# The job of a slot is placed between the scores and the sums of an attention kernel's slot

### Which function is being tuned?

```python
x = x + conv3x3(group_norm(x), w_conv) + b_conv
t = to_tokens(x)                                    # 1024 tokens of 128
h = layer_norm(t)
q = products_of_cosines(h + theta)                  # queries = keys = values, 16 heads of 8
ctx = softmax(q @ q.T / sqrt(8)) @ q                # scores, exp, sums
x1 = layer_norm(h + ctx @ w_comb.T + b_comb)
f = relu((cos(x1[..., :8]) * cos(ry)) @ w1.T + b1) @ w2.T + b2
t = t + layer_norm(x1 + f)
n = layer_norm(t)
t = t + top2_mixture(n, softmax(n @ w_router + b_router), w_expert, b_expert)
```

### Which lines change?

On TensorE the job at END is issued before the sums of the same slot instead of after them, so a slot is scores, job, sums. On VectorE the order of the two that answer to them is turned as well: the job's result is taken first, and `save_sums` comes after it. Nothing else differs; the schedule of jobs is the same.

```diff
@@ TensorE, step_program
                     for at, position, stage, kind, i, j, number in jobs:
                         if at == group and position == MID:
                             job(step, base, where, stage, kind, i, j, number)
-                    if "attend" in stages:
-                        sum_group(step, phase, group, scored)
                     for at, position, stage, kind, i, j, number in jobs:
                         if at == group and position == END:
                             job(step, base, where, stage, kind, i, j, number)
+                    if "attend" in stages:
+                        sum_group(step, phase, group, scored)
@@ VectorE, step_program
-                    if "attend" in stages and group % 16 == 15:
-                        save_sums(step, group // 16)
                     for at, position, stage, kind, i, j, number in jobs:
                         if at == group and position == END and is_whole(kind, j):
                             take(step, phase, base, stage, kind, i, j, number)
+                    if "attend" in stages and group % 16 == 15:
+                        save_sums(step, group // 16)
```

### Where does the old version spend its time?

The page is one execution under the profiler, slowest core; times in us unless marked ns, Lnnn a source line. Parts: engine busy times, 40 slices in busy tenths (PEclk is TensorE's granted clock), DMA queues, the critical chain, the costliest instruction groups (busy, mean ns, idle before and its releaser), DMA issues.

```text
span 4812.4 us, 91702 instructions
## 1 busy us (share of the span) xinstructions
PE 4458.0 (93%) x33764; PEld 1438.0 (30%) x33764; DVE 3144.9 (65%) x7464; ACT 3927.7 (82%) x4129; POOL 1828.7 (38%) x2056
## 2 busy tenths in 40 slices
PE   3799999999999999999999999999999999999994
PEld 1133223333323333323333222333223333232322
DVE  6366667766666766666766666766666766666544
ACT  0888888888888888888888888888888888888980
POOL 2114444324444333444333444333444333444333
PEclk8999999999999999999999999999999999999995
DMA  1110111110111110111110111110111110011100
GB/s 53 47 35 24 41 36 41 45 42 22 41 41 36 45 45 19 41 42 35 45 45 23 37 45 32 45 45 19 40 44 33 45 45 27 32 45 31 37 14 9
DMA packets 82274, 176.29 MB, mean 37 GB/s; under 512 B 6160, under 2 KB 7640, under 8 KB 81824
## 3 DMA queue, kind: packets, MB, share of 16 engines
q1 hardware_dynamic: 81824, 170.29, 11.4%
HBM read 86.31 MB, written 83.89 MB: 35 GB/s over the span
## 4 chain that ended last, share of the span: by engine, by line
PE 61%; POOL 15%; ACT 10%; DVE 6%; issue 6%; DMA 0%; SPq 0%; ACTq 0%; DVEq 0%; POOLq 0%
PE sums_acc L446 25%; ACT probs L578 10%; PE scores L426 9%; PE bank L472 8%; PE bank L519 6%; PE bank L535 5%; POOL hidden L627 4%; PE bank L484 3%; POOL normed_of L644 3%; POOL tokens_of L646 2%; POOL hidden L628 2%; POOL scratch L636 2%; PE bank L528 1%; POOL x L630 1%; PE bank L524 1%
## 5 line engine op out<-in xcount | busy, mean ns | idle before, releaser
L578 ACT ACTIVATE probs<-scores 128x1024 f32<-128x1024 f32 x4096 | 3922.0, 1033 | 753.0 <-PE scores L426 692.2
L446 PE MATMUL sums_acc<-probs,values 128*32 128x512 f32 x16384 | 2188.9, 606 | 0.2
L426 PE MATMUL scores<-queries,keys 32*128 32x512 f16 x8192 | 810.2, 386 | 65.7 <-ACT probs L578 27.9
L602 POOL TENSOR_TENSOR variance<-token_stats,eps 128x4 f32<-128x4 f32 x256 | 52.6, 205 | 1704.2 <-DVE token_stats L805 1704.2
L1018 DVE TENSOR_TENSOR hidden<-bank,gates_unscaled 128x512 f32<-128x512 f32 x512 | 353.5, 691 | 427.3 <-PE bank L535 368.8
L627 POOL TENSOR_TENSOR hidden<-hidden 128x512 f32<-128x512 f32 x256 | 377.1, 1473 | 275.8 <-DVE hidden L1018 271.4
L535 PE MATMUL bank<-w_expert,normed 128*128 128x512 f16 x1536 | 432.6, 392 | 53.1 <-DVE hidden L1018 48.1
L446 PEld LDWEIGHTS sums_acc<-probs,values 128*32 128x32 f32 x16384 | 322.6, 108 | 455.5 <-issue 439.7
L472 PE MATMUL bank<-padded,w_conv 128*128 128x512 f16 x1728 | 438.9, 389 | 20.3 <-DVE padded L796 12.9
L426 PEld LDWEIGHTS scores<-queries,keys 32*128 32x128 f16 x8192 | 205.9, 91 | 727.8 <-ACT probs L578 375.7
L519 PEld LDWEIGHTS bank<-w_project,hidden 128*128 128x128 f32 x2048 | 247.5, 194 | 158.4 <-issue 104.0
(11 more groups left out here) (164 smaller groups left out, 4463.3 us busy)
## 6 DMA issues: line engine op xcount, KB each, us to landing
key_rows<-turned SPq DMA_DIRECT2D x128, 256.0 KB
query_rows<-turned SPq DMA_DIRECT2D x128, 256.0 KB
keys<-key_rows SPq DMA_DIRECT2D x128, 256.0 KB
queries<-query_rows SPq DMA_DIRECT2D x128, 256.0 KB
image<-in_x SPq DMA_DIRECT2D x32, 512.0 KB, 3.6
out_image<-image_out SPq DMA_DIRECT2D x32, 512.0 KB, 3.0
sums<-in_conv_w SPq DMA_DIRECT2D x1, 576.0 KB
probs<-in_expert_w SPq DMA_DIRECT2D x1, 512.0 KB
```

Of the source, the lines that this page charges most:

```text
L426: last = nc.tensor.matmul(scores[pair % 3][:, head % 2 * HALF:(head % 2 + 1) * HALF], keys[rows, quad, 128 * blk:128 * (blk + 1)], queries ...
L446: last = nc.tensor.matmul(sums_acc[STRIP * head:STRIP * (head + 1), :], values[:, blk, 8 * (quad // 2) + 2 * head + quad % 2, :], probs[:, ...
L578: nc.scalar.activation(probs[:, at % RING, :], scores[at % 3][:, :], ACT.Exp, scale=SCORE_SCALE).then_inc(probs_ready, 1)
```

### How long did it take before?

| | |
|---|---|
| median of 3 runs | 4811.74 us |
| the profiled execution's own time / its span | 4814.2 us / 4812.4 us |
| mean granted TensorE clock | 0.979 of full speed |
| PE (TensorE matmuls) busy | 4458.0 us, 93% |
| ACT (ScalarE) busy | 3927.7 us, 82% |
| DVE (VectorE) busy | 3144.9 us, 65% |
| POOL (GpSimd) busy | 1828.7 us, 38% |
| sums, line 446, over 32 x 64 slots | 2188.9 us |
| scores, line 426, over 32 x 64 slots | 810.2 us |
| exponentials, line 578, 4096 | 3922.0 us, 1033 ns each |
| PE waits for the mixture (line 484 <- POOL line 630) | 69.7 us in 31 times |

### Did it help?

Slower: a run takes 3.8% more time than it did.

The changed kernel takes 4995.08 us (median of 6 runs, 4988.95 to 5006.45), the one before 4811.52 us (median of 6 runs, 4810.15 to 4815.4). The ratio is 1.0383 (95% interval 1.037 to 1.0397): 184 us slower, outside the range of the prediction.

What follows compares the result with a forecast made beforehand. TensorE, busy 93% of the span, was taken to bound the kernel. Terms of 1.2 us a step gave 37 us over 31 steps, less a quarter: 4811.7 + 28 = 4840 us, range 4802 to 4866 us.

Steps and rivals of the forecast that it cites:

- TensorE bounds the kernel and its work in a slot stays the same: All slots: TensorE, busy 93% of the span, has unchanged work per slot and between jobs, so in most slots nothing moves.
- The 28 us predicted: Whole kernel: 1.2 us a step, 37 us over 31 steps, less a quarter, added to 4811.7 us.
- The wait of `mean`: After slot 38's job: `mean` waits for `turned`, 22.0 us in all; with sums now between, this wait should go.
- The wait for the gates: Slot 40: `turn_gates` loses the sums after `spread`; its 25.8 us grow by up to 1.07 us a step.
- it nets to 0.2 us: Gates' and `mean`'s waits together, following VectorE's chain from router to gates: a loss of about 0.2 us a step.
- VectorE is late behind slots 15 and 31: VectorE copies sums later, delaying its takes; slot 17's job starts some 0.5 us late, another 0.5 us at slot 32.
- Slots 47 and 63 are neutral: Slots 47 and 63: no change; the first hangs on GpSimd's mixture, whose distance to the gates stays.
- The waits cost 1.2 us a step: Sum of the slot terms: 1.2 us a step, 37 us over 31 steps.
- the absorption: ScalarE-bound slots: they absorb a quarter of the 37 us, leaving 28 us.
- The rival named for a faster kernel: Slots 17, 33: VectorE keeps up, gates no later relative to jobs; 22.0 us saved, 4790 us; chance 0.10 (faster by over 0.2%).

### Why was the prediction wrong?

Main cause: TensorE's clock. Moving the job of slot 40 (`turn_gates`, which waits for the router's gates) ahead of the sums leaves TensorE idle for 1.64 us instead of 0.65 us ahead of it, right after a job of one-column matmuls. In 29 of 31 steps the granted clock then falls from 2.4 to 1.2 GHz for one to three slots: in a step of the longer kind slots 41 to 43 take 11.97 us instead of 6.83. The same matmuls keep TensorE busy for 144.4 us more; that is most of the 184 us lost. Three runs show it. With that one job put back behind the sums, the changed kernel took 4865.92 us instead of 4995.08, and of the difference of the profiled executions 120.0 us were busy time and 6.1 us idle time. With that one job alone moved ahead in the kernel before, it took 4947.2 us instead of 4813.09. With the changed order kept and 0.82 us of useless matmuls put into the wait, it took 4869.61 us.

Point by point:

- TensorE bounds the kernel and its work in a slot stays the same, so in most slots nothing moves. Where the clock holds this is right: from scores to scores most slots are as long as before. The silent half, that the same work takes the same time, failed. This is the step that broke the sum: work was priced at one clock, and waits were priced at their own length. The 28 us predicted (37 us less a quarter) held no term for the clock, which was worth about 144 us.
- The wait of `mean`, a short job in slot 39, goes, 22.0 us in all. Right: 0.8 us is left.
- The wait for the gates grows by up to 1.07 us a step, and with that of `mean` it nets to 0.2 us. Right as far as waits go: it grew from 25.8 to 56.7 us, which less 21.2 us is 9.7 us, 0.3 us a step. What this longer wait does to the clock was left out.
- VectorE is late behind slots 15 and 31, 0.5 us each. Right at slot 17, where the job waits for VectorE 19.5 us (0.6 us a step) instead of 1.7. At slot 33 it is 9.9 us, 0.3 us a step, and the sums of slot 16 wait another 5.0 us, 0.2 us a step, for the copy of `sums_acc`.
- Slots 47 and 63 are neutral. Right: the experts' wait for `bank`, the PSUM tile that all jobs write, is 46.9 us against 48.1, and the wait for the mixture 69.4 us against 69.7.
- The waits cost 1.2 us a step, of which a quarter is absorbed. The 1.2 was right and the absorption was not seen. With both long waits filled by useless matmuls no scores of a steady step ran slow, and a step took 144.47 us against 143.21 for an undisturbed step before: 1.26 us, 39 us in all. That kernel took 4842.52 us, close to the 4840 us that were predicted without a term for the clock, though part of that is luck: it has none of the 7 clock falls that the kernel before has, 6 of them behind the wait of the image job.
- The rival named for a faster kernel, VectorE keeping up, did not occur, and the way in which the time could be much worse than 4866 us was not thought of.

The Trainium skill, page "TensorE: Matmul & The Clock Gate", section "Part 1: The HAM clock gate", says that TensorE runs at 1.2 GHz by default and that activity releases it to 2.4 GHz. The traces agree on the two levels: the eight matmuls of one slot's sums take 1.06 us or 1.93 us, and the slow slots 41 to 43 have a granted clock of 0.53. The Trainium skill, same page, section "HAM oscillation", tells of a kernel that falls back in every pass of its loop over a wait for a transfer. Here it happens over a wait for VectorE, and the 144 us are its price in this case.

### What carries over to other kernels?

A wait on the engine that bounds the kernel costs its length once and, if the clock falls behind it, the slower matmuls as well; here 31 us of added waiting brought 125 us of slower matmuls, about four times as much. Before moving work that covers a wait, look at how long an idle stretch it leaves on that engine. The length alone doesn't tell whether the clock falls, as the next section shows, so compare the busy time of the same instructions after the change, not only the waits. If busy time grows with an unchanged instruction count, read the granted clock by windows; matmuls whose result is thrown away, put into the wait, tell the clock's share from the wait's in one run.

### What did the runs show of the hardware that was not expected?

- An idle time of 1.64 us ahead of the gates' job was followed by a clock fall in 29 of 31 steps, while 0.65 us at the same place was followed by no slow scores. Yet behind the 2.1 us ahead of the image job the clock fell in only 6 of 31 steps of the kernel before. The two places differ in what stands before them: the gates come right after `mean` and `spread`, two jobs of one-column matmuls, while the last job ahead of the image wait has four matmuls of 128 columns, with a whole set of sums behind it. Whether that is the reason was not tried.
- How often the clock falls behind the unchanged wait of 2.1 us depends on more than that wait: in 6 of 31 steps of the kernel before, in 19 with the changed order but the gates' job put back behind the sums, in 20 with the changed order and the gates' wait filled. In the last two an undisturbed step is 1.3 us longer than before. Which property of the step decides it was not tried and stays open. It makes 27 us between the last of them and the kernel in which the image wait is filled too.
- A fall lasts although TensorE never rests behind it: in the step shown, slots 41 to 43 are 11.97 us of unbroken work at a granted clock of 0.53. The falls behind the image job were shorter, with one slow group of scores each.
- The kernel before with the gates' job alone moved ahead spread from 4930.24 to 4966.94 us over four runs, and the changed kernel by 17.5 us over six, while those without the long idle time at the gates stayed within 10 us. That a clock which falls longer in some steps than in others widens the spread is argued; only one run of each kernel was traced.
